# Collecting messages: seven tiles as two roundings, four rows of weights made by ScalarE, two buffers for the second half of the rows

### What does this kernel compute?

```python
msgs = edge_vals[:, None] * x[edge_col]
agg = jax.ops.segment_sum(msgs, edge_row, num_segments=n)
h = (1.0 + eps[0]) * x + agg
h = _bn_relu(h @ W1 + b1, g1, be1)
h = _bn_relu(h @ W2 + b2, g2, be2)
```

### What was edited?

Seven tiles instead of four are handled as two roundings. The weights of four tiles of the second half (tiles 10 to 13) come from ScalarE: absolute difference of node number and id, relu of one minus it, times the weight; VectorE makes the other five. The second half of the rows has two buffers instead of four. ScalarE rounds two buckets ahead of the weights that it makes. Shown without the declarations of semaphores and the helpers that pick a buffer:

```diff
-CX = 4
+CX = 7
+CS = 4
...
-        rows = m.sb("rows", [P, CH, CJ, ROW])
+        rows = m.sb("rows", [P, CH, CA, ROW])
+        rows2 = m.sb("rows2", [P, 2, CJ - CA, ROW])
...
                     for h, (j0, j1) in enumerate(HALVES):
-                        if later(b, CH):
-                            sp.wait_ge(added, 2 * (b - CH) + h + 1)
-                        sp.dma_start(rows[:, u, j0:j1, :], mine[:, j0:j1, :]).then_inc(rows_in[u][h], 16)
+                        if h == 0 and later(b, CH):
+                            sp.wait_ge(added, 2 * (b - CH) + 1)
+                        if h == 1 and later(b, 2):
+                            sp.wait_ge(added, 2 * (b - 2) + 2)
+                        sp.dma_start(rows[:, u] if h == 0 else rows2[:, s], mine[:, j0:j1, :]).then_inc(rows_in[u][h], 16)
                     if later(b, 2):
                         sp.wait_ge(sums_ready, b - 1)
                     sp.dma_start(own[:, s, :], plain[ds(b * P, P), :]).then_inc(own_in[s], 16)
...
-                        for j in range(max(j0, CX), j1):
-                            ins = dve.tensor_scalar(hot_of(s, j), nodes[:], rows[:, u, j, ROW_ID:ROW_ID + 1],
+                        for j in range(CX if h == 0 else CA + CS, j1):
+                            ins = dve.tensor_scalar(hot_of(s, j), nodes[:, s, :], node_of(u, j),
                                                     weight_of(u, j), ALU.is_equal, ALU.mult)
...
                         if h == 0 and later(b, 2):
                             pe.wait_ge(sums_ready, b - 1)
+                        if h == 1:
+                            pe.wait_ge(act_hot_ready, b + 1)
+                            pe.sem_inc(pe_turn, 1)
                         for j in range(max(j0, CX), j1):
...
-                def bucket(b, u, i):
+                def rounded(b, u, i):
                     s = u % 2
                     act.wait_ge(rows_in[u][0], 16 * (i + 1))
                     if later(b, 2):
                         act.wait_ge(added, 2 * (b - 2) + 1)
                     act.sem_inc(act_turn, 1)
                     for j in range(CX):
                         ins = act.activation(high[:, s, j, :], features(u, j), ACT.Copy, scale=weight_of(u, j))
                     ins.then_inc(high_ready, 1)
+
+                def weights(b, u, i):
+                    s = u % 2
+                    steps.restart()
+                    made = hot[:, 2 * (CA - CX):2 * (CA - CX) + CS, :]
+                    act.wait_ge(nodes_ready, b + 1)
+                    act.wait_ge(rows_in[u][1], 16 * (i + 1))
+                    if later(b, 1):
+                        act.wait_ge(added, 2 * b)
+                    act.sem_inc(act_turn, 1)
+                    for j in range(CA, CA + CS):
+                        ins = act.activation(hot_of(s, j), nodes[:, s, :], ACT.Abs, scale=-1.0, bias=node_of(u, j))
+                    steps.link(ins)
+                    steps.link(act.activation(made, made, ACT.Relu, scale=-1.0, bias=one[:, 0:1]))
+                    for j in range(CA, CA + CS):
+                        ins = act.activation(hot_of(s, j), hot_of(s, j), ACT.Copy, scale=weight_of(u, j))
+                    ins.then_inc(act_hot_ready, 1)
+
+                def bucket(b, u, i):
+                    weights(b, u, i)
+                    if not isinstance(b, int) or b + 2 < NBK:
+                        rounded(b + 2, (u + 2) % CH, i if u + 2 < CH else i + 1)
                     if later(b, 1):
                         keep(b - 1, *((i, u - 1) if u else (i - 1, CH - 1)))
```

More of the change, by code:

```diff
@@ L1035, in collect @@
         hot = m.sb("hot", [P, 2 * (CA - CX) + CJ - CA, P])
-        nodes = m.sb("nodes", [P, P])
+        nodes = m.sb("nodes", [P, 2, P])
+        one = m.sb("one", [P, 1])
         own = m.sb("own", [P, 2, D])
@@ L1050, in collect @@
         hot_ready = m.sem("hot_ready")
+        nodes_ready = m.sem("nodes_ready")
+        act_hot_ready = m.sem("act_hot_ready")
+        act_steps = m.sem("act_steps")
         high_ready = m.sem("high_ready")
@@ L1053, in collect @@
         added = m.sem("added")
+        one_set = m.sem("one_set")
         sums_ready = m.sem("sums_ready")
@@ L1096, in chunks_in_turn, with row_of, node_of @@
             chunk(E - GE, True)
+        def row_of(r, j):
+            return rows[:, r, j, :] if j < CA else rows2[:, r % 2, j - CA, :]
         def features(r, j):
-            return rows[:, r, j, 0:D]
+            return row_of(r, j)[:, 0:D]
         def weight_of(r, j):
-            return rows[:, r, j, ROW_W:ROW_W + 1]
+            return row_of(r, j)[:, ROW_W:ROW_W + 1]
+        def node_of(r, j):
+            return row_of(r, j)[:, ROW_ID:ROW_ID + 1]
         def hot_of(s, j):
@@ L1181, in _ @@
                 steps = Steps(dve, steps_sem)
+                dve.memset(one[:], 1.0).then_inc(one_set, 1)
                 dve.memset(hid[:, LAST, :, (NBK - LAST * CH) * P:CN], 0.0)
-                steps.link(dve.tensor_scalar(nodes[:], c.line[:], float(-P), None, ALU.add))
+                steps.link(dve.tensor_scalar(nodes[:, 1, :], c.line[:], float(-P), None, ALU.add))
                 def finish(b, s, uses):
@@ L1200, in bucket @@
                         dve.wait_ge(hot_ready, 2 * b)
-                    steps.link(dve.tensor_scalar(nodes[:], nodes[:], float(P), None, ALU.add))
+                    if later(b, 2):
+                        dve.wait_ge(act_hot_ready, b - 1)
+                    dve.sem_inc(dve_turn, 1)
+                    steps.link(dve.tensor_scalar(nodes[:, s, :], nodes[:, 1 - s, :], float(P), None, ALU.add))
+                    dve.sem_inc(nodes_ready, 1)
                     for h, (j0, j1) in enumerate(HALVES):
@@ L1208, in bucket @@
                             wide = [P, CX, P]
-                            dve.tensor_tensor(exact[:, s], nodes[:].unsqueeze(1).to_broadcast(wide),
+                            dve.tensor_tensor(exact[:, s], nodes[:, s, :].unsqueeze(1).to_broadcast(wide),
                                               rows[:, u, 0:CX, ROW_ID].unsqueeze(2).to_broadcast(wide), ALU.is_equal)
-                        for j in range(max(j0, CX), j1):
-                            ins = dve.tensor_scalar(hot_of(s, j), nodes[:], rows[:, u, j, ROW_ID:ROW_ID + 1],
+                        for j in range(CX if h == 0 else CA + CS, j1):
+                            ins = dve.tensor_scalar(hot_of(s, j), nodes[:, s, :], node_of(u, j),
                                                     weight_of(u, j), ALU.is_equal, ALU.mult)
@@ L1227, in slow_bucket @@
                     dve.memset(acc, 0.0)
-                    steps.link(dve.tensor_scalar(nodes[:], nodes[:], float(P), None, ALU.add))
+                    steps.link(dve.tensor_scalar(nodes[:, 1, :], nodes[:, 1, :], float(P), None, ALU.add))
                     def chunk(e, final):
@@ L1241, in chunk @@
                         for t in range(GT):
-                            ins = dve.tensor_scalar(hot[:, t, :], nodes[:], source[:, t:t + 1], w_col[:, t:t + 1],
+                            ins = dve.tensor_scalar(hot[:, t, :], nodes[:, 1, :], source[:, t:t + 1], w_col[:, t:t + 1],
                                                     ALU.is_equal, ALU.mult)
@@ L1314, in _ @@
                 general = act.value_load(c.flag[0:1, 0:1], min_val=0, max_val=1)
-                def bucket(b, u, i):
+                steps = Steps(act, act_steps)
+                def rounded(b, u, i):
                     s = u % 2
@@ L1340, in _ @@
                 with act.Else():
+                    act.wait_ge(one_set, 1)
+                    act.sem_inc(act_turn, 1)
+                    rounded(0, 0, 0)
+                    rounded(1, 1, 0)
                     all_buckets(act, bucket)
```

### Where does the old version spend its time?

How to read it: one execution, slowest core, us unless ns; L and a number is a source line. 1 busy time by engine, 2 the same in 40 slices (tenths; PEclk the granted TensorE clock), 3 DMA queues, 4 the chain that set the end, 5 groups by cost and what they waited for, 6 DMA issues and landing times. The chain is left out here.

```text
span 3421.5 us, 70218 instructions
## 1 busy us (share of the span) xinstructions
PE 2881.4 (84%) x20200; PEld 2408.4 (70%) x20201; DVE 2420.3 (71%) x5948; ACT 1670.3 (49%) x3267; POOL 746.9 (22%) x730
## 2 busy tenths in 40 slices
PE   4676668888888886999999998886898989489998
PEld 2233338777777776888888887665676767389998
DVE  8887547777677775888888886765666565566665
ACT  3564346666666664222222222674666766543332
POOL 1000005555555563000000000030212121112222
PEclk9898559999999998999999999997999999789999
DMA  2332017777777777898998896002334443466664
GB/s 44 108 111 70 1 38 290 295 296 291 282 295 292 290 297 288 336 339 329 344 339 339 335 345 231 0 0 74 127 144 151 153 154 139 168 196 209 212 210 144
DMA packets 214807, 710.52 MB, mean 208 GB/s; under 512 B 28496, under 2 KB 104314, under 8 KB 189515
## 3 DMA queue, kind: packets, MB, share of 16 engines
q1 hardware_dynamic: 130778, 405.55, 34.2%
q0 software_dynamic: 83952, 304.02, 22.8%
HBM read 383.91 MB, written 340.05 MB: 212 GB/s over the span
## 5 line engine op out<-in xcount | busy, mean ns | idle before, releaser
L1277 PE MATMUL coll_ps_sum<-coll_rows,coll_hot 128*128 128x256 f32 x2940 | 656.0, 380 | 20.4 <-DVE coll_hot L1212 20.3
L939 PE MATMUL send_ps_msg<-send_parts,send_pick 128*128 128x256 f32 x3584 | 551.5, 298 | 112.2 <-ACT send_msg L979 99.0
L1277 PEld LDWEIGHTS coll_ps_sum<-coll_rows,coll_hot 128*128 128x128 f32 x2940 | 550.9, 190 | 96.4 <-DVE coll_hot L1212 23.7
L979 ACT ACTIVATE send_msg<-send_ps_msg 128x1024 f32<-128x1024 f32 x448 | 454.7, 1027 | 226.6 <-PE send_ps_msg L939 192.0
L939 PEld LDWEIGHTS send_ps_msg<-send_parts,send_pick 128*128 128x128 f32 x3584 | 469.2, 195 | 135.4 <-DVE send_pick L842 67.5
L794 POOL DMA_INDIRECT messages<-send_msg,send_to x448 | 478.6, 1068 | 358.2 <-ACT send_msg L979 211.8
L842 DVE TENSOR_SCALAR send_pick<-send_ps_local,edges_down 128x512 fp32r<-128x512 f32 x448 | 334.2, 746 | 197.6 <-PE send_ps_local L927 171.0
L1212 DVE TENSOR_SCALAR coll_hot<-coll_nodes,coll_rows 128x128 f32<-128x128 f32 x1470 | 393.6, 341 | 2.5 <-issue 0.9
L1331 ACT ACTIVATE nodes_hid<-coll_ps_turned 128x256 f32 (+1 forms) x98 | 37.7, 384 | 550.6 <-PE coll_ps_turned L1112 550.6
L1896 DVE TENSOR_TENSOR gate_act_lo<-gate_act_h,gate_act_hi 128x512 fp32r<-128x512 f32 x200 | 140.6, 703 | 171.6 <-ACT gate_act_hi L1806 161.0
L2327 PE MATMUL exp_ps_y<-exp_w_hi,exp_hT_hi 128*128 x840 | 247.0, 294 | 0.9 <-DVE exp_hT_lo L2279 0.9
(11 more groups left out here) (317 smaller groups left out, 5852.3 us busy)
## 6 DMA issues: line engine op xcount, KB each, us to landing
coll_rows<-messages SPq DMA_DIRECT2D x98, 1300.0 KB, 7.0
coll_rows<-messages SPq DMA_DIRECT2D x98, 1170.0 KB, 9.5
exp_pay<-regions SPq DMA_DIRECT2D x105, 646.0 KB
send_window<-node_rows SPq DMA_DIRECT2D x112, 128.0 KB
node_rows<-sort_xn SPq DMA_DIRECT2D x25, 512.0 KB, 5.0
coll_own<-node_rows SPq DMA_DIRECT2D x98, 128.0 KB, 3.7
sort_xt<-in_x_dram SPq DMA_DIRECT2D x24, 512.0 KB, 4.3
gate_xt<-in_x_dram SPq DMA_DIRECT2D x24, 384.0 KB
```

The costliest lines, as they stand in the source:

```text
L939: ins = pe.matmul(ps_msg[:, q % 2, a, :], pick[:, q * RUN + a, :], parts[:, s % 2, part, :], start=(part == 0), stop=(part == 1))
L979: act.activation(msg[:, s, q, :, 0:D], ps_msg[:, q % 2, :, :], ACT.Copy).then_inc(kept, 1)
L1277: ins = pe.matmul(ps_sum[:, s, 0:D], hot_of(s, j), features(u, j), start=(j == CX), stop=(j == CJ - 1))
```

### How long did it take before?

| | before |
|---|---|
| median time of the runs | 3425.48 us |
| the profiled execution: time / span | 3423.3 us / 3421.5 us |
| PE, PEld, DVE, ACT busy, share of the span | 84%, 70%, 71%, 49% |
| fp32 matmuls of `collect`, L1277, x2940 (two instructions a tile) | 656.0 us |
| rows of weights of `collect` on DVE, L1212, x1470 | 393.6 us |
| roundings of `collect` on ACT, L1323, x392 | 166.5 us |
| first and last fp32 matmul of `collect` start at | 1348.2 us, 2119.9 us |
| granted TensorE clock, mean over the span | 0.934 |

### What did the forecast say?

An in-order loop through SyncE, ScalarE and TensorE was to bound the kernel: 9.3 + 3.0 + 0.5 + 3.6 + 4.0 = 20.4 us for two buckets, so +2.55 x 97 = +247 us. Predicted 3670 us, range 3605 to 3725.

### Did it help?

The edit cost 9.3% of the run time.

The changed kernel takes 3745.86 us (median of 8 runs, 3742.02 to 3753.15), the kernel before, in the same comparison, 3427.45 us. The ratio is 1.0932, with a 95% interval of 1.0916 to 1.0948: 318 us slower. The forecast had the direction and the loop, but its range, 3605 to 3725 us, ended 21 us too early.

A forecast was written before the change was run, and what follows sets the result against it.

The forecast's parts named there:

- the direction: The whole kernel: slower by over 0.2%, given a chance of 0.88.
- the loop: First-half load of b+2, its rounding on ScalarE, weights of b+1, TensorE's second half: 10.2 us a bucket, +247 us in all.
- TensorE is the bound before: Where the change acts, TensorE was said to be busy 197.2 of 200 us at full clock, with DMA at 0.90.
- a tile as two roundings costs it less than an fp32 tile: On TensorE 0.32 against 0.44 us a tile; three tiles moved save 0.36-0.4 us a bucket.
- The first half of b+2 is issued 3.45 us after TensorE has finished bucket b-1: SyncE issues it 1.45 us after the sum, at S+3.45; landing 5.5 to 6.5 us later, about S+9.3.
- Roundings 3.0, storing 0.5, weights 3.6 us: ScalarE's work in order after the first half of b+2 lands: seven roundings, storing, then the weights of b+1.
- TensorE's nine second-half tiles: Last link of the loop, after ScalarE's weights: 9 x 0.44 = 4.0 us, and then b+1 is finished.
- a pair of buckets 20.4 us: The loop's sum for two buckets, 9.3 + 3.0 + 0.5 + 3.6 + 4.0 us, or 10.2 us each.
- 7.65 us a bucket: The time a bucket was said to take in the kernel before, where the change acts.
- The way to the other side: ScalarE's order holds nothing up; TensorE keeps 0.38 us x 98 = 37 us: 3388 us; faster by over 0.2%: 0.09.

### Why the prediction missed: the loop was right, the clock behind it was left out

The main cause of the 318 us is an in-order loop over two engines' programs. Call b the bucket whose messages TensorE is about to add up. ScalarE rounds the first-half rows of bucket b+2 before it makes the weights of b+1, and SyncE issues that first half only behind the second half and the own rows of b+1, which wait for TensorE and for the sum of b-1. Each order alone costs at most 0.9%; together they put a transfer of 5.9 us, 2.9 us of roundings, 0.4 us of storing and 3.35 us of weights in a row, with TensorE waiting. On top of it, the idle time that the loop makes lowers TensorE's granted clock (0.88 over the stage instead of 1.00). Moving only SyncE's transfer of the next first half forward brought the time to 3426.76 us, 1.0007 of the kernel before; rounding one bucket ahead instead of two brought it to 3453.57 us. The slower kernel took 3745.86 us, the one before 3427.45 us.

The Trainium skill, on its page "PSUM — Partial Sum Buffer", section "Engine vs sequencer instructions", calls ScalarE's queue strict FIFO. The trace agrees: ScalarE's weights of the next bucket, for which everything was there at 1807.98 us (VectorE started its share of them then), stood behind a wait of 5.79 us for rows of the bucket after it and behind the rounding of those rows, and began at 1812.47 us.

Point by point:

- TensorE is the bound before, and a tile as two roundings costs it less than an fp32 tile: right. In the changed kernel 116.7 + 97.2 us for 686 matmuls of each kind is 0.31 us a tile, where 0.32 was said, against 656.0/1470 = 0.45 us. Three tiles in 98 buckets are worth 39 us of TensorE, and none of it was seen.
- The first half of b+2 is issued 3.45 us after TensorE has finished bucket b-1, and lands at 9.3: measured 3.3 and 9.2 us (from 1800.2 to 1803.50 and 1809.39). The forecast took 5.5 to 6.5 us for the transfer from a view whose median was 8.1 us; 5.9 us bears that choice out, with the DMA share down from 0.89 to 0.64.
- Roundings 3.0, storing 0.5, weights 3.6 us: measured 2.9, 0.4 and 3.35. ScalarE's terms were 0.45 us too large together, small beside what follows.
- TensorE's nine second-half tiles take 9 x 0.44 = 4.0 us, and a pair of buckets 20.4 us: this is the step that failed. The price was read in a stage where the granted clock stood at 1.00 and TensorE was busy 197.2 of 200 us. The forecast itself put TensorE idle for some 3 us a bucket, and then kept the price of an engine that never idles. In fact the idle time falls on every other bucket, 4.90 us at once, the granted clock behind it is 0.52 and 0.63, and the nine tiles take 5.9 us; in the pair behind it they take 6.9 us. These two pairs take 21.57 and 22.95 us, and the mean of the stage is 22.3 us.
- The size of that term was measured by filling the wait. With ten useless matmuls a bucket in the idle stretch the granted clock is 0.99 instead of 0.88, the fp32 matmuls of the stage take 534.4 instead of 641.4 us, and the kernel takes 3661.04 us. That is the predicted 3670 us within 9 us. So the loop at full clock is worth at most 3661.0 - 3423.6 = 237 us (3423.6 us is the kernel before, measured beside that run), for which the forecast had 247, and the clock at least 3745.9 - 3661.0 = 85 us, for which it had nothing; at most and at least, as the useless matmuls may cost something themselves. That the forecast of the loop comes within 10 us is in part luck. ScalarE's terms in it were 0.45 us too large, and a pair takes more on the mean of the stage, 20.5 us, than one pair read from the trace with the wait filled, 19.90 us; the two nearly cancel and give the forecast's 20.4. And it counted from 7.65 us a bucket, where the kernel before takes 772/98 = 7.88 us over the stage, which makes 22 us over 97 buckets.
- Two buffers for the second half: the forecast gave them no part beyond the wait behind which that half is issued, and the runs bear it out. With four tiles as two roundings, two buffers gave 3661.25 us and four gave 3656.22 us.
- The way to the other side, that the order holds nothing up and 37 us are kept, wasn't met even where the loop was taken away: with the first halves issued earlier TensorE idles 69.8 us ahead of its fp32 matmuls instead of 20.4, and the kernel ends level with the one before. Part of that is the wait for ScalarE's weights, which need a buffer that TensorE has just left; what else holds this order back was not tested.

The Trainium skill, on its page "TensorE: Matmul & The Clock Gate", section "HAM oscillation — how this bites in real kernels", tells of a matmul loop whose wait for a transfer lowers the clock in every round, so that each round starts at the low level. By that rule the second halves had to be priced at a lower clock once the forecast had TensorE idle in each turn of the loop. The trace agrees: 0.52 and 0.63 behind 4.90 us of idle time, in every other bucket.

### What carries over to other kernels?

When work is moved to another engine or further ahead, write down for each in-order queue what stands between a wait and the next useful thing, and follow the chain across the queues until it closes: here one place in either of two orders was worth 292 to 319 us, and two more buffers (with four tiles as two roundings) 5 us, which is within the noise. Once a forecast says that TensorE will idle, its matmuls may no longer be priced at the clock of the busy stage; ask whether the idle time comes in one piece. And if a profile calls a matmul's wait "issue", look in the timeline at what ended just before it.

### What did the runs show of the hardware?

Useless matmuls in a wait made the kernel faster: 235 us of them on TensorE took 85 us off the time, since the stage then ran at a granted clock of 0.99 and not 0.88, and its fp32 matmuls took 534.4 us instead of 641.4. The low clock is not seen in the idle time but behind it: in the 4.90 us in which TensorE stands idle the granted clock reads 1.00, and in the 2 us after them 0.52, while TensorE is busy throughout. Idle stretches of 0.4 to 1.4 us, in the runs with the first halves issued earlier and with the filled wait, left the second halves at full speed (24 instructions in 5.42 us).
